# Eight-core sandwich block (recurrent attention layer, then mixture of experts): weights, constants and statistics of the first block loaded and computed in another order

## The chip, the cores and the metric

The kernel runs on all 8 cores of one Trainium2 chip. Each core works on its own two sequences of the batch and the cores exchange nothing. The metric is the device time in microseconds of the slowest core. The median of three runs before the change is 2697.49 us, from 2696.95 to 2703.33 us.

A core has a matrix engine (TensorE, PE in the profile), a vector engine (VectorE, DVE), ScalarE (ACT), GpSimd (POOL) and SyncE (SP). Each runs its own list of instructions in order, and they wait for each other with semaphores. Sixteen DMA engines per core move data. They take work from queues: SP's queue and ScalarE's queue are filled by hardware, GpSimd's queue by software, and only transfers on GpSimd's queue change float32 into bf16 on the way.

## What is computed

```python
def _L0_attn_ref(x, ...):
    h = rmsnorm(x, norm1_w)
    local = causal_depthwise_conv(h, conv_w)          # 7 taps
    decay = jnp.clip(jax.nn.sigmoid(h @ Wdecay + bdecay), 0.05, 0.95)
    gate = jax.nn.sigmoid(h @ Wgate + bgate)
    ...
    state = jnp.cumsum(weighted_updates, axis=1) * cumdecay * state_scale
    mem = (h @ Wk @ M.T) @ Wmem * mem_scale
    combined = jnp.concatenate([local, state, mem], axis=-1) @ Wc + bc
    mixed = x + combined
    h2 = rmsnorm(mixed, norm2_w)
    return mixed + jax.nn.silu(h2 @ Wg) * (h2 @ Wup) @ Wdown

x = x + _layernorm(_L0_attn_ref(_layernorm(x), ...))
x = x + _layernorm(_L0_ffn_ref(_layernorm(x), ...))   # 8 experts, top 2, and a shared expert
```

x is 16 sequences of 2048 rows of 1024 float32 numbers. Wdecay and Wgate are 1024 x 1024.

## The kernel before

A core's two sequences are cut into 8 blocks (F = 0 to 7) of 512 rows, and a block into 4 tiles of 128 rows. The program is written engine by engine, so the order of the instructions on each engine is the order of the code. It has three stages: the recurrent layer over the 8 blocks (the first 620 us or so), its feed-forward part with `Wg`, `Wup` and `Wdown` (to about 2060 us), and the experts. Only the first 120 us are touched, the head of the first stage. There the work of block 0 goes as follows.

SP issues the loads of x tiles 0 to 3 (`load_x`, L391, 512 KB each), then 16 loads of constants (L422), then x tiles 4 to 7, which are the second x block. All the constants raise one semaphore, `consts_in`. GpSimd issues the weights into its software queue: Wdecay and Wgate each in two column halves (L513, L514: the first halves raise `wz_in[0]`, the second `wz_in[1]`), then Wk, Wmem, M and the three parts of Wc. All of them are turned from float32 into bf16 on the way, and all lie in one queue.

DVE waits for all 16 constants, copies the unit matrix to bf16 (`eye_b`, L1056) and scales `n2w` (L1057). It takes the statistics of x tiles 0 to 3 (L1064, L1068). GpSimd turns the variances into factors (L551 to L555), and DVE finishes them (L1078 to L1081). Then DVE builds the 56 diagonal matrices `diags` of the convolution (L1107), each from `eye_f` and a column of `cw_c`. ScalarE writes the normalized rows `hn` (`normed`, L1382).

TensorE waits for `dve_setup`, which counts the 56 diagonals too. It transposes `hn` (`turn_x`, L720), ScalarE writes the result as `hT` (`take_x`, L1391), and after all eight parts of it TensorE begins the loop over the 8 column groups c. In each it makes 8 matmuls with `WdV` and 8 with `WgV` (both L773) and 7 with the diagonals (L783). ScalarE takes the sigmoids (L1424, L1426). DVE runs the recurrence of the group (`decay`, L1088 to L1101), and after every second group also the statistics of one x tile of the next block, so tile 4 after c = 1, tile 5 after c = 3 and so on. TensorE may run up to two groups ahead of DVE. After the loop TensorE works on `WkV` (L791), folds the memory matrices (L744, L753) and, after a wait for `wc_in`, multiplies by Wc (L814).

## Time and profile before

| | us |
|---|---|
| median of three runs | 2697.49 |
| the profiled execution | 2712.05 |
| its span on the slowest core (core 6) | 2710.5 |
| the other cores' spans | 2678.7 to 2704.4 |
| TensorE busy on core 6 | 2493.8 (92% of the span) |

The profile is of one execution, on its slowest core, core 6. The page lists each engine's busy time and cuts the span into 40 slices of 68 us. In the first slice TensorE is busy for one tenth, in nearly all the others for nine tenths or more, and only the last six fall below. Every time in the rows below counts from the start of the span. A wait is shown as idle time ahead of an instruction, with what ended it. A transfer is shown by its issue and by its landing, the time from issue to the last byte.

### The profile page before, as it was taken

What the parts mean: (1) busy time and instruction counts of PE and PEld (TensorE: products, weight loads), DVE (VectorE), ACT (ScalarE), POOL (GpSimd) and SP (SyncE); (2) the same over time, 40 slices, a digit from 0 to 9 for tenths busy, and PEclk for the clock granted to TensorE, in tenths of its full rate; (3) what the DMA queues carried; (4) which work ended last, traced back from release to release, by engine and by line L of the source; (5) the groups of instructions that cost most, each with busy time, mean ns of one, the idle gap of its engine ahead of it and who ended that gap; (6) DMA issues with size and microseconds to landing.
All of it is one profiled execution on the core that took longest, in us unless ns stands there. A gap on an engine that the chain in (4) does not pass through costs nothing.

```text
span 2710.5 us, 36527 instructions; the slowest of 8 cores (2678.7 to 2710.5 us)
## 1 busy us (share of the span) xinstructions
PE 2493.8 (92%) x12409; PEld 1162.6 (43%) x12650; DVE 1069.4 (39%) x1789; ACT 749.1 (28%) x1181; POOL 443.2 (16%) x724
## 2 busy tenths in 40 slices
PE   1999999999999999999999999999998899998753
PEld 0444444444444444444444444444443455444211
DVE  2766666676221413314133251431413231443243
ACT  1545555554210111201112011020111444444221
POOL 2011111000100201101001010010111122444244
PEclk9999999999999999999999999999999999999876
DMA  9488887614874795887978979785675556889776
GB/s 183 80 123 140 140 141 124 112 65 123 195 193 145 238 238 195 238 204 231 215 215 226 219 222 234 236 251 188 237 271 211 197 178 180 239 243 225 221 178 147
DMA packets 183233, 517.83 MB, mean 191 GB/s; under 512 B 48391, under 2 KB 96135, under 8 KB 154000
## 3 DMA queue, kind: packets, MB, share of 16 engines
q1 hardware_dynamic: 92784, 327.92, 38.2%
q0 software_dynamic: 89984, 185.46, 35.3%
q8 instruction: 110, 1.80, 0.3%
q10 hardware_dynamic: 288, 2.10, 0.2%
q14 instruction: 67, 0.55, 0.1%
HBM read 446.58 MB, written 160.43 MB: 224 GB/s over the span
## 4 chain that ended last, share of the span: by engine, by line
PE 76%; DVE 8%; DMA 6%; issue 4%; POOL 2%; ACT 2%; SPq 1%; DVEq 0%; POOLq 0%; ACTq 0%
PE pp L871 32%; PE pp L892 16%; PE pp L814 6%; PE pp L773 5%; PE pp L971 4%; PE pp L995 4%; PE pp L783 2%; DVE cd L1091 1%; DVE st_f L1098 1%; DMA xg<-scr_xn,TOK 1%; PE pp L720 1%; PE pp L953 1%; PE pp L916 1%; DVE bns L1064 1%; PE pp L944 1%
## 5 line engine op out<-in xcount | busy, mean ns | idle before, releaser
L871 PE MATMUL pp<-h2Tin,ring 128*128 128x512 bf16 x4014 | 909.9, 388 | 10.9 <-DVE h2Tin L1173 3.7
L871 PEld LDWEIGHTS pp<-h2Tin,ring 128*128 128x128 bf16 x4096 | 406.9, 99 | 510.1 <-issue 96.0
L1473 ACT ACTIVATE slu<-pp 128x512 f32<-128x512 f32 x256 | 152.9, 597 | 1064.1 <-PE pp L871 1064.0
L892 PE MATMUL pp<-ring,gT 128*128 128x512 bf16 x2001 | 439.8, 379 | 2.6
L1300 DVE TENSOR_TENSOR gT<-slu,pp 128x512 bf16<-128x512 f32 x256 | 176.1, 688 | 583.0 <-PE pp L871 579.9
L892 PEld LDWEIGHTS pp<-ring,gT 128*128 128x128 bf16 x2048 | 199.8, 98 | 239.7
L1314 DVE TENSOR_TENSOR zb<-zb,pp 128x512 f32<-128x512 f32 x64 | 44.0, 688 | 373.8 <-PE pp L892 373.8
L605 POOL TENSOR_SCALAR rz<-mvz 128x1 f32<-128x1 f32 x32 | 7.1, 221 | 923.3 <-DVE mvz L1148 923.3
L971 PE MATMUL pp<-page,xgT 128*128 x620 | 153.4, 391 | 4.6 <-issue 3.2
L995 PE MATMUL pp<-page,hgT 128*128 x617 | 147.3, 379 | 2.7 <-ACT yev L1502 2.2
L773 PE MATMUL pp<-hT,WdV 128*128 128x512 bf16 x502 | 120.4, 379 | 3.1 <-ACT hT L1391 2.6
L773 PE MATMUL pp<-hT,WgV 128*128 128x512 bf16 x500 | 120.3, 379 | 0.6
L814 PE MATMUL pp<-Wc1V,locT 128*128 128x512 bf16 x497 | 113.8, 379 | 7.5 <-ACT kT L1433 5.8
L1331 DVE COPY xgT<-pp 128x1024 bf16<-128x1024 bf16 x78 | 53.8, 690 | 159.5 <-PE pp L953 159.5
L814 PE MATMUL pp<-Wc2V,stT 128*128 128x512 bf16 x503 | 115.1, 379 | 0.5
L595 POOL DMA_INDIRECT xg<-scr_xn,TOK x78 | 78.4, 1005 | 179.0 <-PE pp L953 160.3
L783 PE MATMUL pp<-hT,diags 128*128 128x512 bf16 x439 | 106.8, 379 | 0.5
L1134 DVE SCALAR_TENSOR_TENSOR xr<-pp,NMRc,xr 128x512 f32<-128x512 f32 x64 | 44.5, 746 | 126.6 <-PE pp L814 125.7
L995 PEld LDWEIGHTS pp<-page,hgT 128*128 128x128 bf16 x624 | 61.2, 98 | 77.3 <-issue 6.4
L971 PEld LDWEIGHTS pp<-page,xgT 128*128 128x128 bf16 x624 | 62.5, 100 | 69.1 <-issue 10.4
L916 PE MATMUL pp<-xsL,Ws1L 128*128 128x512 bf16 x126 | 37.8, 466 | 52.4 <-ACT hsT L1486 44.1
L1502 ACT COPY yev<-pp 128x512 f32<-128x512 f32 x156 | 84.2, 596 | 6.1 <-DMA scr_y<-yev 6.0
(195 smaller groups left out, 2478.6 us busy)
## 6 DMA issues: line engine op xcount, KB each, us to landing
ring<-scr_w SPq DMA_DIRECT2D x192, 1024.0 KB, 8.4
scr_y<-yev SPq DMA_DIRECT2D x78, 512.0 KB, 4.3
xr<-x SPq DMA_DIRECT2D x32, 512.0 KB, 8.9
scr_mix<-xr SPq DMA_DIRECT2D x32, 512.0 KB, 3.1
zb<-scr_mix POOLq DMA_DIRECT2D x32, 512.0 KB, 10.4
xb<-x POOLq DMA_DIRECT2D x32, 512.0 KB, 7.8
scr_e<-W POOLq DMA_DIRECT2D x16, 1024.0 KB, 61.4
y<-zb POOLq DMA_DIRECT2D x32, 512.0 KB, 6.7
```

The source lines that it names most:

```text
L595: pool.indirect_dma_start(out=xg[n % NXG][:], out_offset=None, in_=scr_xn[s], in_offset=bass.IndirectOffsetOnAxis(ap=TOK[s][:, n % TJ:n % ...
L773: i = pe.matmul(bank(b0), wv[:, kc, c * P:(c + 1) * P], hT[:, kc, HP:HP + FT], start=(kc == 0), stop=(kc == DC - 1))
L783: i = pe.matmul(bank(4 + c % 2), diags[:, idx * P:(idx + 1) * P], hT[:, c, HP - s:HP + FT - s], start=(s == 0), stop=(s == 6))
L814: i = pe.matmul(half(pt, hh), lhs, half(rhs, hh), start=(kc == 0), stop=(kc == 17))
L871: i = pe.matmul(bank(2 * (fc % 2) + kind), wv[:, kc, (fc % 4) * P:(fc % 4 + 1) * P], src[:, kc, :], start=(kc == 0), stop=(kc == DC - 1))
L892: i = pe.matmul(bank(4 + tt), gT[:, 8 * q + fc, tt * P:(tt + 1) * P], wv[:, fc, :], start=(q == 0 and fc == 0), stop=(q == 3 and fc == 7))
L916: i = pe.matmul(bank(2 + hc % 2), wv[:, kc, hc * P:(hc + 1) * P], src[:, kc, :], start=(kc == 0), stop=(kc == DC - 1))
L971: i = pe.matmul(bank(1), xgT[n % 2][:, kc, :], page[kc][:, bass.ds(v * H, H)], start=False, stop=(kc == DC - 1))
L995: i = pe.matmul(half(pp[2], hh), hgT[:, hc, :], page[8 + 2 * hc + hh][:, bass.ds(v * FT, FT)], start=(hc == 0), stop=(hc == 3))
L1300: v.tensor_mul(gT[:, fc, :], slu[fc % 2][:], bank(2 * (fc % 2) + 1)).then_inc(ff_ready, 1)
L1473: s.activation(slu[fc % 2][:], bank(2 * (fc % 2)), AF.Silu).then_inc(silu_ready, 1)
L1502: s.copy(half(yev[n % 2], hh), half(pp[2], hh)).then_inc(y_copied, 1)
```

## The change

Four things change, all in the head.

- GpSimd loads Wdecay whole and then Wgate whole, in full rows of 1024 numbers, in place of four halves. `wz_in[0]` now tells of Wdecay and `wz_in[1]` of Wgate. TensorE waits for each ahead of the group's matmuls that read it.
- Five constants go by ScalarE's queue: `eye_f` first (its own semaphore `eye_in`), then `cw_c`, `n1w`, `bd_c` and `bg_c` (`cols_in`). The other 11 stay on SP's queue. ScalarE also makes one small activation into `hn` before the first real one.
- DVE waits for `eye_in` alone ahead of the cast and the statistics. The diagonals stay behind the statistics on DVE, but TensorE no longer waits for them ahead of the transposes: it waits for `eye_ready` there, and for the 7 diagonals that a column group needs (`diag_ready`) ahead of that group. The scaling of `n2w` moves behind the diagonals, with the wait for SP's 11 constants.
- SP issues the second x block only after `wz_in[1]`, that is, after Wgate has landed.

On TensorE, at the start of its program, stands before (hn are the normalized rows, hT their transpose):

```order
L720 MATMUL pp<-eye_b,hn 128x128 [waits dve_setup,hn_ready]
L720 MATMUL pp<-eye_b,hn 128x128 x31
L773 MATMUL pp<-hT,WdV 128x512 [waits hT_ready,wz_in0]
L773 MATMUL pp<-hT,WdV 128x512 x7
L773 MATMUL pp<-hT,WgV 128x512 x8
L783 MATMUL pp<-hT,diags 128x512 [waits halo_ready]
```

The same place on TensorE after the change:

```order
L718 MATMUL pp<-eye_b,hn 128x128 [waits eye_ready,hn_ready]
L718 MATMUL pp<-eye_b,hn 128x128 x31
L770 MATMUL pp<-hT,WdV 128x512 [waits hT_ready,wz_in0]
L770 MATMUL pp<-hT,WdV 128x512 x7
L770 MATMUL pp<-hT,WgV 128x512 [waits wz_in1]
L770 MATMUL pp<-hT,WgV 128x512 x7
L781 MATMUL pp<-hT,diags 128x512 [waits halo_ready,diag_ready]
```

No matmul has moved; the diagonals are waited for three steps later, and there is a new wait ahead of the first matmul with WgV.

On SP, the end of the constants and the second x block before:

```order
L422 DMA full<-full_i 128x16
L422 DMA jrow<-jrow_i 128x40
L422 DMA pcol<-pcol_i 128x1
L422 DMA bs1c<-bs_c 128x4
L391 DMA xr<-x 128x1024 x4
```

The same place on SP after the change:

```order
L421 DMA full<-full_i 128x16
L421 DMA jrow<-jrow_i 128x40
L421 DMA pcol<-pcol_i 128x1
L421 DMA bs1c<-bs_c 128x4
L391 DMA xr<-x 128x1024 [waits wz_in1]
L391 DMA xr<-x 128x1024 x3
```

The four loads of the second x block stand in the same place, now behind a wait for Wgate.

```diff
--- before.py
+++ after.py
@@ -305,9 +305,9 @@
 
         pool_own = sem("pool_own"); dve_own = sem("dve_own"); act_own = sem("act_own")
 
-        consts_in = sem("consts_in"); gateW_in = sem("gateW_in"); route_in = sem("route_in")
-        dve_setup = sem("dve_setup")
-        N_SETUP = 1 + 1 + 1 + 1 + 2 + 2 + 1 + DC * 7
+        eye_in = sem("eye_in"); cols_in = sem("cols_in"); consts_in = sem("consts_in"); gateW_in = sem("gateW_in"); route_in = sem("route_in")
+        dve_setup = sem("dve_setup"); eye_ready = sem("eye_ready"); diag_ready = sem("diag_ready")
+        N_SETUP = 1 + 1 + 1 + 1 + 1 + 2
 
         wz_in = [sem(f"wz_in{i}") for i in range(2)]
         wk_in = sem("wk_in"); wmem_in = sem("wmem_in"); wc_in = sem("wc_in")
@@ -415,11 +415,11 @@
 
             for tt in range(TPF):
                 load_x(tt)
-            for dst, src in ((eye_f[:], eye_i), (n1w[:], n1w_i), (n2w[:], n2w_i), (bd_c[:], bd_i),
-                             (bg_c[:], bg_i), (cw_c[:], cw_i), (sscol[:], ss_i),
+            for dst, src in ((n2w[:], n2w_i), (sscol[:], ss_i),
                              (mscol[:], ms_i), (rscol[:], rs_i), (bcb[:], bc_i), (wrev[:, 0], wrev_i),
                              (mask[:], mask_i), (full[:, 0], full_i), (jrow[:, :, 0], jrow_i), (pcol[:], pcol_i), (bs1c[:], bs1_i)):
                 sp.dma_start(out=dst, in_=src).then_inc(consts_in, 16)
+            w.wait_ge(wz_in[1], 16)
             for tt in range(TPF):
                 load_x(TPF + tt)
 
@@ -508,10 +508,8 @@
             w = Waits(pool)
             own = Chain(w, pool_own)
             own.step(pool.memset(neghalf[:], -0.5))
-            for h in range(2):
-                cs = slice(h * FT, (h + 1) * FT)
-                pool.dma_start(out=WdV[:, :, cs], in_=kcn(Wdecay[:, cs])).then_inc(wz_in[h], 16)
-                pool.dma_start(out=WgV[:, :, cs], in_=kcn(Wgate[:, cs])).then_inc(wz_in[h], 16)
+            pool.dma_start(out=WdV[:], in_=kcn(Wdecay)).then_inc(wz_in[0], 16)
+            pool.dma_start(out=WgV[:], in_=kcn(Wgate)).then_inc(wz_in[1], 16)
             pool.dma_start(out=WkV[:], in_=kcn(Wk)).then_inc(wk_in, 16)
             pool.dma_start(out=WmV[:], in_=kcn(Wmem)).then_inc(wmem_in, 16)
             pool.dma_start(out=M_b[:], in_=kcn(M_i)).then_inc(wmem_in, 16)
@@ -756,7 +754,7 @@
                         i.then_inc(Y_acc, 1)
                 w.wait_ge(Y_ready, 4)
 
-            w.wait_ge(dve_setup, N_SETUP)
+            w.wait_ge(eye_ready, 1)
 
 
             turn_x(0)
@@ -766,9 +764,8 @@
                     N = F * DC + c
                     if c >= 2:
                         w.wait_ge(sig_ready, 2 * (N - 1))
-                    if F == 0:
-                        w.wait_ge(wz_in[c // 4], 32)
                     for wv, b0 in ((WdV, 2 * (c % 2)), (WgV, 2 * (c % 2) + 1)):
+                        w.wait_ge(wz_in[b0 % 2], 16)
                         for kc in range(DC):
                             i = pe.matmul(bank(b0), wv[:, kc, c * P:(c + 1) * P], hT[:, kc, HP:HP + FT],
                                           start=(kc == 0), stop=(kc == DC - 1))
@@ -778,6 +775,7 @@
                     elif F > 0:
                         w.wait_ge(mixed_ready, 2 * TPF * F)
                     w.wait_ge(halo_ready, F + 1)
+                    w.wait_ge(diag_ready, 7 * min(F * DC + c + 1, DC))
                     for s in range(7):
                         idx = c * 7 + (6 - s)
                         i = pe.matmul(bank(4 + c % 2), diags[:, idx * P:(idx + 1) * P],
@@ -1052,9 +1050,8 @@
             v.memset(ones_p[:], 1.0).then_inc(dve_setup, 1)
             for i in range(2):
                 v.memset(GF[i][:, :, E:E + 1], 1.0).then_inc(dve_setup, 1)
-            w.wait_ge(consts_in, 16 * 16)
-            v.tensor_copy(eye_b[:], eye_f[:]).then_inc(dve_setup, 1)
-            v.tensor_scalar_mul(n2w[:], n2w[:], float(np.sqrt(D))).then_inc(dve_setup, 1)
+            w.wait_ge(eye_in, 16)
+            v.tensor_copy(eye_b[:], eye_f[:]).then_inc(eye_ready, 1)
 
 
             def row_stats(G):
@@ -1104,8 +1101,9 @@
                 row_stats(tt)
             block_stats(0)
             for idx in range(DC * 7):
+                w.wait_ge(cols_in, 16 * 4)
                 v.tensor_scalar_mul(diags[:, idx * P:(idx + 1) * P], eye_f[:],
-                                    cw_c[:, idx:idx + 1]).then_inc(dve_setup, 1)
+                                    cw_c[:, idx:idx + 1]).then_inc(diag_ready, 1)
             for F in range(NB):
                 if F % NF == 0:
                     own.sync()
@@ -1114,6 +1112,8 @@
                     own.sync()
                 if F == 0:
                     w.wait_ge(dve_setup, N_SETUP)
+                    w.wait_ge(consts_in, 16 * 11)
+                    own.step(v.tensor_scalar_mul(n2w[:], n2w[:], float(np.sqrt(D))))
                 for c in range(DC):
                     decay(F, c)
                     if c % 2 == 1 and F + 1 < NB:
@@ -1394,6 +1394,7 @@
             def scaled_state(F, c):
                 N = F * DC + c
                 w.wait_ge(scan_ready, N + 1)
+                w.wait_ge(consts_in, 16 * 11)
                 if F > 0:
                     w.wait_ge(comb_acc, 2 * TPF * F)
                 s.activation(stT[:, c], st_f[c % 2][:], AF.Identity, scale=sscol[:]).then_inc(st_ready, 1)
@@ -1410,9 +1411,14 @@
                 w.wait_ge(r2_ready, G + 1)
                 s.activation(h2[:, tt], xr[:, G % 8], AF.Identity, scale=R2c[:, G:G + 1]).then_inc(h2_ready, 1)
 
-            w.wait_ge(consts_in, 16 * 16)
-            w.wait_ge(dve_setup, 9)
+            s.dma_start(out=eye_f[:], in_=eye_i).then_inc(eye_in, 16)
+            for dst, src in ((cw_c[:], cw_i), (n1w[:], n1w_i), (bd_c[:], bd_i), (bg_c[:], bg_i)):
+                s.dma_start(out=dst, in_=src).then_inc(cols_in, 16)
+            w.wait_ge(dve_setup, N_SETUP)
+            own.step(s.activation(hn[:, 0, 0:1], zerosF[:, 0:1], AF.Identity, scale=zerosF[:, 0:1]))
+            own.sync()
             normed(0)
+            w.wait_ge(cols_in, 16 * 4)
             take_x(0)
             for F in range(NB):
                 for c in range(DC):
```

## Rows read from the trace of the kernel before

**Rows 1.** Spans and granted clock of the cores, slowest core.
```profile
core 6: 2710.5 us, clock 0.966
```

**Rows 2.** Waits in the first 200 us, core 6: total, times, longest (us).
```profile
PE pp L720 <- DVE diags L1107: 55.1, 1, 55.1
...
DVE eye_b L1056 <- DMA bs1c<-bs_c: 31.9, 1, 31.9
```

**Rows 3.** Timeline of core 6: start us, duration us, engine, line, operation, idle before.
```profile
40.56 0.24 POOL L551 TENSOR_SCALAR ve<-mv 128x4 f32<-128x4 f32 x1 [27.16 <-DVE mv L1068]
...
43.74 0.16 DVE L1081 SCALAR_TENSOR_TENSOR NMSc<-mv,S1c 128x4 f32<-128x4 f32 x1
43.83 11.05 DVE L1107 TENSOR_SCALAR diags<-eye_f,cwcol 128x128 bf16<-128x128 f32 x56
43.98 1.28 ACT L1382 ACT_TABLE_LOAD   x1 [43.98 <-DVE NMSc L1081]
45.28 4.64 ACT L1382 ACTIVATE hn<-xr,NMSc,S1c 128x1024 bf16<-128x1024 f32 x4
...
55.14 3.57 PE L720 MATMUL pp<-eye_b,hn 128*128 128x128 bf16 x32 [55.14 <-DVE diags L1107]
...
61.29 1.89 PE L773 MATMUL pp<-hT,WdV 128*128 128x512 bf16 x8 [2.58 <-ACT hT L1391]
...
63.02 1.89 PE L773 MATMUL pp<-hT,WgV 128*128 128x512 bf16 x8
```

**Rows 4.** Timeline of DVE, core 6, statistics of x tile 4.
```profile
75.64 1.29 DVE L1064 BATCH_NORM_STATS2 bns<-xr 128x6 f32<-128x512 f32 x2
```

**Rows 5.** Chain of waits, core 6, first matmuls with Wc: start, us, what.
```profile
116.57 4.26 PE pp L814 x19
```

**Rows 6.** By tile WdV, its two halves, issued at 1.66 and 3.66.
```profile
DMA to landing us min/median/max: 18.7/29.7/40.7
```

**Rows 7.** By tile WgV, its two halves, issued at 2.75 and 4.52.
```profile
DMA to landing us min/median/max: 27.1/36.7/46.4
```

**Rows 8.** DMA issues: KB each, us to landing; issued at 8.51 and 9.38.
```profile
Wc1V<-Wc POOLq DMA_DIRECT2D x1, 2048.0 KB, 74.3
Wc2V<-Wc POOLq DMA_DIRECT2D x1, 2048.0 KB, 85.7
```

**Rows 9.** By tile xr, issues of 1.1 to 2.5 us (first x block).
```profile
DMA to landing us min/median/max: 4.7/8.3/11.2
```

**Rows 10.** By tile xr, issues of 18.4 to 23.0 us (second x block).
```profile
DMA to landing us min/median/max: 19.3/21.1/21.9
```

**Rows 11.** DMA queues from 33 to 44 us: packets, MB, share of 16 engines.
```profile
q0 software_dynamic: 999, 1.01, 65.4%
q1 hardware_dynamic: 439, 1.54, 43.3%
```

**Rows 12.** Windows, core 6: length, busy time by engine, PEclk, DMA share, GB/s.
```profile
40.00:50.00 10.00, 0.00 (x0) 0.00 (x0) 6.75 (x37) 5.92 (x5) 2.61 (x5) 1.00 1.14 173
50.00:60.00 10.00, 3.57 (x32) 3.34 (x32) 4.91 (x27) 3.70 (x7) 0.00 (x0) 1.00 1.11 159
...
2545.50:2551.10 5.60, 5.60 (x14) 2.02 (x15) 0.00 (x0) 0.69 (x1) 3.12 (x4) 0.50 0.73 222
```

**Rows 13.** Timeline of TensorE on core 1, its first matmuls.
```profile
60.18 3.57 PE L773 MATMUL pp<-hT,WdV 128*128 128x512 bf16 x8 [2.58 <-ACT hT L1391]
63.54 3.12 PE L773 MATMUL pp<-hT,WgV 128*128 128x512 bf16 x8
66.50 1.68 PE L783 MATMUL pp<-hT,diags 128*128 128x512 bf16 x7
```

**Rows 14.** Timeline of TensorE on core 6, restarts after waits.
```profile
2545.49 9.85 PE L916 MATMUL pp<-xsL,Ws1L 128*128 128x512 bf16 x32 [8.20 <-DMA xsL<-scr_xnT]
...
2663.30 5.53 PE L916 MATMUL pp<-xsL,Ws1L 128*128 128x512 bf16 x16 [15.44 <-ACT hsT L1486]
```

## The prediction

> **What bounds the kernel now.** I read the cores first: core 6 is the slowest, and the page is its own [rows 1]. Then the page's slices: TensorE is busy nearly everywhere but in the first slice. So time taken from the head is kept, as long as what follows the head depends on TensorE's own progress, and it does: the casts of the later weights and the later x loads all wait for counts that TensorE's work raises. The question is only by how much TensorE's first long run of matmuls moves forward.
>
> The waits of the head name two causes [rows 2]. TensorE's first instruction waits 55.1 us for the diagonals, and DVE waits 31.9 us for the last constant. The timeline gives the chain [rows 3]: the last constant lands at 34.0, after which DVE takes the statistics of four tiles; GpSimd's part begins at 40.56, DVE's last step ends at 43.9; the diagonals run from 43.83 to 54.88 while ScalarE is done with `hn` at 49.92; the transposes start at 55.14, the matmuls with WdV at 61.29, those with WgV at 63.02. From there TensorE hardly stops. The start of WgV is the point I measure the gain at, because the changed kernel has a new wait just there.
>
> **Part by part.**
>
> *Constants and statistics.* Without the wait for 16 constants DVE begins when `eye_f` and x tile 0 are there. The first x block lands 4.7 to 11.2 us after its issue, so the last tile is there at 2.5 + 11.2 = 13.7 [rows 9]. The five constants on ScalarE's queue now share the DMA engines with these tiles, so I allow 2 us more and say 15.5. The statistics of the last tile take 1.5 us (1.29 for the two halves of a tile [rows 4] and 0.2 to join them), then from 40.56 to 43.9 another 3.4 us, then 6.2 us to the end of `hn` (43.74 to 49.92) less the table load ahead of it, which the small activation takes out of the chain (45.28 - 43.98 = 1.3), then from the transposes to WdV 6.15 us (61.29 - 55.14) and 0.2 us between [rows 3]. In all 15.5 + 1.5 + 3.4 + 4.9 + 0.2 + 6.15: WdV could start at 31.7. `cols_in` is needed by the diagonals at 20.5 and by ScalarE at about 27; its four transfers are small and stand at the front of their queue, so I cost them at nothing, and would have to be over 10 us late before they mattered.
>
> *Diagonals.* They cost DVE the same 11.05 us [rows 3], now from about 20.5 to 31.5. The first seven are wanted after the first WgV group, which is past 40 (below). They are hidden by the wait for the weights; if that cover were gone they would cost nothing either, since seven take 1.4 us and DVE needs less for each group of seven than TensorE for a column group.
>
> *Weights.* This is what is late next. In the kernel before, the second Wdecay half lands at 3.66 + 40.7 = 44.4 [rows 6] and the second Wgate half at 4.52 + 46.4 = 50.9 [rows 7]. Nobody waited for them, since the first halves were enough until c = 4. Now the first WgV matmul waits for all of Wgate, so a column half that could serve at 29.9 (2.75 + 27.1) is given up, and the landing of the whole sets the start. Two things bring that landing forward. First, the second x block no longer shares the engines. From 33 to 44 us the x tiles used 43.3% of 11 us for 1.54 MB [rows 11], so its 2.1 MB used 43.3% x 11 x 2.1 / 1.54 = 6.5 us. Second, the full rows. Wc2V lands 9.38 + 85.7 = 95.1, Wc1V at 8.51 + 74.3 = 82.8 [rows 8]: 12.3 us for 2048 KB in full rows, 6.15 us per 1024 KB. The two last halves land 6.5 us apart for 1024 KB. That saves 0.35 us for each of four, 1.4 us. So Wgate lands at 50.9 - 6.5 - 1.4 = 43.0. The bound from below lets the two weights go alone from where the first x block has landed: 13.7 + 2 x 12.3 = 38.3, as if what they get done before that paid for all the constants. The bound from above is 50.9, where nothing is gained. I take 42.9, close to the first way, because it starts from a landing of this very tile. WgV starts at 43.1; WdV at 31.7 is hidden under it.
>
> *The new wait and the clock.* TensorE now makes 8 matmuls with WdV and then stands for some 8 us ahead of WgV. On core 6 the head shows no slow matmul at all: 8 with WdV take 61.29 to 63.02, 1.73 us [rows 3]. Read from that row, the restart costs nothing. Core 1 shows the other case: its 8 WdV matmuls take 60.18 to 63.54, 3.36 us, and the 8 WgV ones 63.54 to 66.50, 2.96 us, so it ran at half the pace (1.2 GHz, not 2.4) for part of them too, a loss of 1.2 us behind the start of WgV [rows 13]. And on core 6 itself, after waits of 8.20 and 15.44 us [rows 14], 5.6 us went at granted clock 0.50 [rows 12], a loss of 2.8 us, and 16 matmuls took 5.53 us in place of 3.6, a loss of 1.9 us. The nearest rows are these two, so I take 2.4 us, with 0 and 2.8 as ends. The Trainium skill ("TensorE: Matmul & The Clock Gate", section "What's actually happening") says that the throttled state is the default and that activity releases it, which speaks against this change, since it puts a pause in front of the long run. By core 6's own first matmuls the gain would be 2.4 us larger, by this rule it is as I have it; core 1's rows side with the rule.
>
> *Second x block.* It is issued at about 43 on SP, where nothing urgent is queued behind it (the next is the store of block 0's result). Tile 4 is wanted by DVE at 75.64 - 63.02 = 12.6 us after WgV starts [rows 4], so at about 58. Before, tile 4 landed at 18.4 + 19.3 = 37.7 and the last one at 23.0 + 21.6 = 44.6 [rows 10], so one tile per 2.3 us beside the software queue, and the first tile of all took 4.7 us [rows 9]. So tile 4 lands at about 50 and tile 7 before 60, while tiles 5 to 7 are wanted every 10 us or so. I cost it at nothing; the cover is 8 us and more.
>
> *Later weights.* The engines are kept full until Wc2V lands, before and after, and the bytes are the same, so Wc2V lands at 95.1 - 1.4 = 93.7. It is wanted at 116.57 [rows 5] less the gain, so a gain of over 22.8 us can't be had. With 17.5 it is wanted at 99, and costs nothing.
>
> **Sum.** Core 6: 63.02 - 43.1 - 2.4 = 17.5 us. A core that started slowly as core 1 did has the loss of 1.2 us in its time before and started 0.5 us later: 63.54 + 1.2 - 43.1 - 2.4 = 19.2. Which of the two the slowest core is in a timed run is chance, so I take 18.5. Against the profiled execution: 2712.05, of which 1.5 us lie outside the span and stay, to 2693.5. That execution is 14.6 us above the median of the three runs; nothing in the head depends on how long the later stages are, so I take the same gain off the median: 2697.5 - 18.5 = 2679.0.
>
> **Rivals.**
>
> *The weights land no earlier (12%).* If the software queue goes at its own pace, taking the x tiles away frees engines that it can't use. Then Wgate lands at 50.9 as before and the gain is 63.02 - 51.1 - 2.4 = 9.5, so 2688. For it: the queue's packets wait for descriptors that GpSimd's software writes. Against it: its share was 65.4% beside the x tiles [rows 11] and the two together kept the engines full; from 50 to 60 us, with the software queue alone, they were just as full at 1.11 [rows 12].
>
> *Wc becomes the bound (11%).* If Wgate lands near 38.3, the start moves by 24.5 and the gain less the restart would be 22.1; with a cheap restart more. But `wc_in` at 93.7 to 95.1 allows 21.5 to 22.8. Gain 22, so 2675.5.
>
> *DVE holds up the software queue (4%).* The diagonals are now built (20.5 to 31.5) while Wdecay and Wgate are on their way; before, the weights that were wanted early had landed. If DVE's work stopped the queue for its 11.05 us, Wgate would land at 54 and the gain would be 6.5 to 8, so 2690. Before, the same 56 instructions ran from 43.83 to 54.88 beside the same queue and the share of the DMA engines stayed at 1.14 and 1.11 [rows 12]. The Trainium skill ("SBUF — State Buffer", section "SBUF: two separate sides") has such a rule, that a DVE operation in a two-port mode locks GpSimd out and starves its descriptors; this trace does not agree for transfers whose issue instructions are done. By it the time would be 2690.
>
> *The second x block starves (3%), slower.* If its packets, issued last, had to wait until the software queue is empty, tile 4 would land at about 95. DVE wants it at 58, TensorE can run two column groups (46 matmuls of 0.216 us, 9.9 us) past DVE, so TensorE would stop for 27 us; less the gain of 18.5 that is 8.5 slower, 2706. It decides from a landing of tile 4 at 58 + 9.9 + 18.5 = 86 on. Against it: the x tiles of [rows 11] got 43.3% beside the same queue, and landed 21.9 us after issue at the longest with 16 constants ahead of them [rows 10].
>
> *It moves, but other time covers it (4%).* The cores' spans differ with the clock granted later (0.966 on core 6); a worse draw by 10 us would make it look the same.
>
> **How the numbers follow.** The forecast has 66%: 2679.0, its own range 2676 to 2683. The range for 8 in 10 takes in the Wc bound below and the weights that land no earlier above, and 2 us for the spread of the median: 2672 to 2689. A measurement here can tell about 0.3%, 8.1 us, so faster is below 2689.4. Faster: 66 + 11 + most of 12 and a little of the rest, 88%. Same: 8%. Slower: 4%, the starved block and a bad draw.
>
> **What would show it.** In the profile after, TensorE's first WgV matmul should wait some 8 us for WgV, start near 43, and the granted clock or the pace should be half just behind it. The diagonals should stand between 20 and 32. DVE should not wait for an x tile in the column groups. The first matmul with Wc should start near 99 and not wait for a transfer. I would be wrong if WgV starts past 48 (the queue has its own pace), if L814 waits for Wc (I underrate the gain), or if the stages behind the head are longer than before.

## The result, and the profile after

The changed kernel takes 2677.06 us, against 2697.49 us before: a gain of 20.4 us. The ratio is 0.9925, with a 95% interval from 0.9907 to 0.9944, which is 15 to 25 us. The forecast was 2679.0 us, 18.5 us less than before. The profiled execution after the change took 2672.13 us, and its slowest core is core 7. In some executions a whole die runs at a lower clock, and the times and ratios here leave these out; of e6 and e8 below too few are left for a ratio.

The waits of the changed kernel in the first 200 us, core 7 (engine and line waited for, total, times, longest):

```profile
PE pp L718 <- ACT hn L1382: 25.3, 1, 25.3
...
PE pp L770 <- DMA WgV<-Wgate: 8.9, 1, 8.9
DVE n2w L1116 <- DMA bs1c<-bs_c: 8.9, 1, 8.9
...
DVE eye_b L1054 <- DMA eye_f<-eye_i: 3.0, 1, 3.0
```

Both waits of [rows 2] have become shorter. TensorE begins after 25.3 us and not 55.1, and what releases it is the last normalized row, not the diagonals. DVE begins after `eye_f` alone. In their place stands the wait for Wgate, 8.9 us. There is also one on DVE, as long, for the last small constant, `bs1c`.

The timeline of core 7 over the same steps as [rows 3]:

```profile
15.25 1.29 DVE L1061 BATCH_NORM_STATS2 bns<-xr 128x6 f32<-128x512 f32 x2 [2.26 <-DMA xr<-x]
...
17.04 0.23 POOL L549 TENSOR_SCALAR ve<-mv 128x4 f32<-128x4 f32 x1 [5.42 <-DVE mv L1065]
...
20.33 11.06 DVE L1105 TENSOR_SCALAR diags<-eye_f,cwcol 128x128 bf16<-128x128 f32 x56
20.48 4.64 ACT L1382 ACTIVATE hn<-xr,NMSc,S1c 128x1024 bf16<-128x1024 f32 x4 [14.73 <-DVE NMSc L1078]
...
25.27 3.57 PE L718 MATMUL pp<-eye_b,hn 128*128 128x128 bf16 x32 [25.27 <-ACT hn L1382]
...
31.43 3.34 PE L770 MATMUL pp<-hT,WdV 128*128 128x512 bf16 x8 [2.59 <-ACT hT L1391]
...
40.28 0.17 DVE L1116 TENSOR_SCALAR n2w<-n2w 128x8 f32<-128x8 f32 x1 [8.87 <-DMA bs1c<-bs_c]
...
43.69 3.57 PE L770 MATMUL pp<-hT,WgV 128*128 128x512 bf16 x8 [8.91 <-DMA WgV<-Wgate]
...
58.45 1.29 DVE L1061 BATCH_NORM_STATS2 bns<-xr 128x6 f32<-128x512 f32 x2
```

WdV starts at 31.43, 30 us earlier than in [rows 3]. WgV starts at 43.69, 19 us earlier, behind its landing. The eight WgV matmuls take 3.57 us and not 1.89. The WdV matmuls ahead of them are slow too (3.34 us), but the wait for Wgate hides that. The last row is the statistics of x tile 4, without a wait.

The DMA issues of the changed kernel (KB each, us to landing; WgV was issued at 2.75 and Wc2V at 7.64):

```profile
WgV<-Wgate POOLq DMA_DIRECT2D x1, 2048.0 KB, 40.8
...
Wc2V<-Wc POOLq DMA_DIRECT2D x1, 2048.0 KB, 87.2
...
bs1c<-bs_c SPq DMA_DIRECT2D x1, 2.0 KB, 25.7
```

Wgate lands at 43.55 and Wc2V at 94.8. Windows of core 7 (length, busy time of PE, its weight loads, DVE, ACT, POOL, then granted clock, DMA share, GB/s):

```profile
20.00:32.00 12.00, 4.14 (x34) 3.62 (x35) 11.31 (x61) 9.39 (x12) 0.00 (x0) 1.00 1.11 187
...
43.60:48.80 5.20, 5.12 (x14) 1.90 (x15) 0.65 (x2) 0.69 (x1) 0.00 (x0) 0.57 1.13 165
```

From 20 to 32 us DVE builds diagonals for 11 us beside the software queue, and the DMA engines stay as full as in [rows 12]. From 43.6 to 48.8 TensorE's clock is granted at 0.57, behind the pause. The chain of waits ends the head with a row that answers to [rows 5], with no transfer ahead of it:

```profile
99.13 0.24 issue
99.38 10.74 PE pp L812 x49
```

### The profile page after: what moved, and what is told of

It is laid out like the page before. It is cut to its first block, busy times and chain, and to the rows that moved or that the text cites. A ratio compares the mean times of both kernels' runs of the same rounds, so it can differ in the third digit from the quotient of the medians.

```text
span 2670.6 us, 36780 instructions; the slowest of 8 cores (2654.1 to 2670.6 us)
## 1 busy us (share of the span) xinstructions
PE 2489.2 (93%) x12650; PEld 1157.0 (43%) x12650; DVE 1070.4 (40%) x1789; ACT 750.8 (28%) x1182; POOL 440.8 (17%) x722
## 4 chain that ended last, share of the span: by engine, by line
PE 81%; DMA 8%; DVE 4%; issue 3%; POOL 2%; ACT 1%; SPq 1%; DVEq 0%; POOLq 0%; ACTq 0%
PE pp L869 32%; PE pp L890 17%; PE pp L812 8%; PE pp L770 7%; PE pp L969 4%; PE pp L993 3%; PE pp L781 3%; DMA y<-yb 2%; DMA yb<-scr_y,SL 2%; DMA WgV<-Wgate 2%; PE pp L718 1%; PE pp L914 1%; PE pp L951 1%; PE pp L942 1%; SPq L403 1%
## 5 line engine op out<-in xcount | busy, mean ns | idle before, releaser
L869 PE MATMUL pp<-h2Tin,ring 128*128 128x512 bf16 x4096 | 888.4, 379 | 4.7 <-DVE h2Tin L1173 3.7
L869 PEld LDWEIGHTS pp<-h2Tin,ring 128*128 128x128 bf16 x4096 | 400.5, 98 | 488.1 <-issue 8.3
L1088 DVE TENSOR_TENSOR_SCAN cd<-dk,carA,zerosF 128x513 f32<-128x513 f32 x64 | 82.4, 1288 | 6.7
```

Source lines behind the costliest of these rows:

```text
L869: i = pe.matmul(bank(2 * (fc % 2) + kind), wv[:, kc, (fc % 4) * P:(fc % 4 + 1) * P], src[:, kc, :], start=(kc == 0), stop=(kc == DC - 1))
L1088: own.step(v.tensor_tensor_scan(cd[z][:], dk[z][:], zerosF[:], carA[:, c:c + 1], ALU.mult, ALU.add))
```

## Where each kernel stands in the head

Ten more kernels ran. The table gives the mean over the 8 cores of each profiled execution: when the last piece of Wgate lands, when the first matmul with WgV and the first with Wc start, and when the feed-forward part starts. The last column is the ratio of times to the kernel before with its 95% interval. The intervals reach some 4 to 16 us each way, so most of these kernels are told apart by the trace alone. How far a trace can do it is shown by kernels that have the same program up to the first matmul with Wc. In the changed kernel, e4 and e6 Wgate lands at 43.5, 43.8 and 43.8, in e3 and e5 at 44.2 and 44.9, but in e1 and e9 at 51.2 and 49.1, with WgV at 38.1 and 36.3. So a difference of up to 2 us between two rows can be the difference of two executions.

| kernel | Wgate lands | WgV starts | Wc starts | feed-forward starts | ratio |
|---|---|---|---|---|---|
| before | 49.2 | 63.0 | 117.1 | 694.4 | 1 |
| changed | 43.5 | 43.6 | 99.7 | 676.5 | 0.9925 (0.9907 to 0.9944) |
| e1, halves, x early | 51.2 | 38.1 | 96.5 | 675.9 | 0.9931 (0.9904 to 0.9957) |
| e2, whole, x early | 46.1 | 46.2 | 102.3 | 679.1 | 0.9952 (0.9916 to 0.9989) |
| e3, halves, x later | 44.2 | 34.7 | 96.9 | 674.2 | 0.9924 (0.9900 to 0.9948) |
| e4, pause filled | 43.8 | 44.0 | 97.8 | 674.5 | 0.9922 (0.9898 to 0.9947) |
| e5, e3 and two tiles ahead | 44.9 | 35.1 | 96.3 | 673.3 | 0.9933 (0.9906 to 0.9960) |
| e6, changed and two tiles ahead | 43.8 | 43.9 | 99.4 | 676.0 | none |
| e7, weights and x only | 41.2 | 73.8 | 127.9 | 705.0 | 1.0031 (1.0017 to 1.0045) |
| e8, x ahead of constants | 48.8 | 48.9 | 104.8 | 681.4 | none |
| e9, e1 and two tiles ahead | 49.1 | 36.3 | 90.1 | 667.2 | 0.9881 (0.9842 to 0.9920) |
| e10, x after first halves | 50.3 | 34.5 | 88.5 | 665.6 | 0.9881 (0.9823 to 0.9940) |

On this mean over the cores the change moves the first Wc matmul by 17.4 us and the feed-forward part by 17.9. The measured 20.4 has 17.9 inside its interval; the 2.5 us between them are not explained. They don't come from taking the slowest core, since the mean of the eight cores' spans falls by 20.7 us (from 2684.8, measured in the next round, to 2664.1). The spans of the profile before can't be set against those after core by core, because cores 4 to 7 had 25 to 28 short stretches at a granted clock of 0.81 each in that execution and no core had one after. The head lies ahead of all of them.

## Experiments

### Is it the constants, the rows or the x block?

**e1**: of the change only the constants and the statistics are left.

```diff
-            w.wait_ge(wz_in[1], 16)
             for tt in range(TPF):
                 load_x(TPF + tt)
-            pool.dma_start(out=WdV[:], in_=kcn(Wdecay)).then_inc(wz_in[0], 16)
-            pool.dma_start(out=WgV[:], in_=kcn(Wgate)).then_inc(wz_in[1], 16)
+            for h in range(2):
+                cs = slice(h * FT, (h + 1) * FT)
+                pool.dma_start(out=WdV[:, :, cs], in_=kcn(Wdecay[:, cs])).then_inc(wz_in[h], 16)
+                pool.dma_start(out=WgV[:, :, cs], in_=kcn(Wgate[:, cs])).then_inc(wz_in[h], 16)
-                        w.wait_ge(wz_in[b0 % 2], 16)
+                        if F == 0:
+                            w.wait_ge(wz_in[c // 4], 32)
```

> The changed kernel with Wdecay and Wgate again in column halves and the second x block again issued at once: of the change only the constants on ScalarE's queue and the statistics ahead of the diagonals are left. Theory 1 (the landing of whole Wgate is what holds the changed kernel back): the first halves land by about 30, so WgV follows WdV without a pause and starts near 34.8, not 43.7; the next late thing is Wc, wanted at 34.8 + 54 = 89 and landed at 95 to 96, so the first matmul with Wc waits 6 to 7 us and starts near 96, 3 us earlier than in the changed kernel: 2674. Theory 2 (full rows and the later x block carry the gain): the weights land late again and this kernel loses 6 us or more against the changed one, 2683 or above.

Measured: WgV starts at 38.1 and not at 34.8, since TensorE waits ahead of WdV for the first halves, 3.7 us on core 1 and 6.9 us on the mean of the cores. Wc starts at 96.5, as theory 1 had it. But the feed-forward part starts only 0.6 us earlier than in the changed kernel, and the ratio, 0.9931, is the same within the interval. The timeline of TensorE in e1, core 1, tells why:

```profile
75.69 1.89 PE L791 MATMUL pp<-hT,WkV 128*128 128x512 bf16 x8
78.40 1.91 PE L743 MATMUL pp<-M_b,WmV 128*128 128x256 bf16 x16 [0.82 <-ACT kT L1441]
81.41 7.07 PE L752 MATMUL pp<-Wc3V,XT 128*128 128x512 bf16 x32 [1.09 <-ACT XT L1446]
95.94 5.93 PE L814 MATMUL pp<-Wc1V,locT 128*128 128x512 bf16 x16 [7.46 <-DMA Wc2V<-Wc]
```

TensorE waits 7.46 us for Wc2V here, the longest such wait of the eight cores (4.1 to 7.5, 5.2 on the mean), and then the 16 matmuls take 5.93 us where 3.61 are usual: 2.3 us go to the half clock behind the pause, about as much as behind the wait for Wgate in the changed kernel. So what e1 keeps of the change brings the whole gain, and theory 2 falls. It keeps three things together, the constants on ScalarE's queue, the statistics that no longer wait for the other 11, and the later wait for the diagonals; no run takes these apart.

**e2**: the changed kernel, second x block at once.

```diff
-            w.wait_ge(wz_in[1], 16)
             for tt in range(TPF):
                 load_x(TPF + tt)
```

> The changed kernel with the second x block issued at once, as before the change. Theory 1 (x tiles and weights share the engines): Wgate lands 6.5 us later, near 50, WgV starts there, and the run takes 2683.5. Theory 2 (the software queue keeps its own pace): Wgate lands near 43.5 as in the changed kernel, and the run takes 2677.

Measured: Wgate lands at 46.1, 2.6 us later than in the changed kernel (2.3 us later than in e4 and e6). That is neither theory's number: not 6.5, and not nothing. **e3** is the same comparison with column halves:

```diff
-            w.wait_ge(wz_in[1], 16)
+            w.wait_ge(wz_in[1], 32)
             for tt in range(TPF):
                 load_x(TPF + tt)
```

(and the halves of e1).

> The changed kernel with the weights in column halves, and the second x block still issued after the last weight half has landed. Theory 1: WgV starts near 34.8; the x block is issued near 45 and its tile 4 lands near 51, wanted by DVE at 34.8 + 14.5 = 49, so DVE waits about 2 us, covered by the two column groups that TensorE may run ahead; Wc lands near 95 and sets the start of its matmuls, so the time is that of the kernel with only the constants moved, 2674. Theory 2 (a late x block costs its wait in full): 2 to 4 us slower than that, 2676 to 2678.

Measured: the last half of Wgate lands at 44.2, against 51.2 in e1: here the x block costs 7.0 us, near the 6.5 worked out from [rows 11]. The same comparison between e5 and e9 below, which differ in the same way, gives 4.2 us. So the x block costs more beside halves than beside full rows. The landings give the reason. With the x block early the last of the 11 small constants lands at 30.1 with halves (e1) and at 40.7 with full rows (e2), and the x block stands behind the constants on SP's queue. In e2, core 3, the issues (KB each, us to landing; `bs1c` was issued at 15 or so):

```profile
WgV<-Wgate POOLq DMA_DIRECT2D x1, 2048.0 KB, 44.4
bs1c<-bs_c SPq DMA_DIRECT2D x1, 2.0 KB, 27.2
```

From the first of the 11 constants to the last it takes 23.3 us in e2 and 15.7 in e1. The number of packets tells why. Here are the two queues from 16 to 30 us, first in e1 and then in e2, both on core 3 (q0 is GpSimd's queue with the weights, q1 SP's; packets, MB, share of 16 engines):

```profile
q0 software_dynamic: 1336, 1.34, 65.6%
q1 hardware_dynamic: 1340, 1.63, 43.5%
...
q0 software_dynamic: 908, 1.83, 85.0%
q1 hardware_dynamic: 909, 0.58, 18.8%
```

While both queues have work, they move the same number of packets, whatever the size of each: SP's queue gets one packet through for each packet of weights. A packet of weights holds 1 KB in halves and 2 KB in full rows, and by the shares above it takes an engine 110 ns or 210 ns. So beside full rows SP's queue advances more slowly, by 909 packets in place of 1340. On each of the other cores of both traces the two counts are as close. In e2 x tiles 4 to 7 landed from 44 to 51, so most of the block moved after Wgate was in.

As to e3's own question: DVE waited for x tile 4, 5.1 us on core 0, and not 2.

```profile
55.15 1.29 DVE L1064 BATCH_NORM_STATS2 bns<-xr 128x6 f32<-128x512 f32 x2 [5.12 <-DMA xr<-x]
```

The feed-forward part still starts 1.7 us earlier than in e1, which is no more than two executions can differ by. Neither this nor the times can tell theory 1 from 2 here.

**e8** puts the x block ahead of the constants, to test that reason.

```diff
             for tt in range(TPF):
                 load_x(tt)
+            for tt in range(TPF):
+                load_x(TPF + tt)
             for dst, src in ((n2w[:], n2w_i), (sscol[:], ss_i),
 ...
-            w.wait_ge(wz_in[1], 16)
-            for tt in range(TPF):
-                load_x(TPF + tt)
```

> The changed kernel with the second x block issued by SP right behind the first one and ahead of the 11 constants, with no wait. Theory 1 (with the x block issued early but behind the constants, Wgate landed only 2.6 us later than in the changed kernel, not 6.5, because the constants held the x block back until 41 us): here the x tiles 4 to 7 land by about 30, all inside the weights' time, and Wgate lands 6 to 7 us later than in the changed kernel, near 50; WgV starts there. Theory 2 (in full rows the weights lose less to x tiles whatever their time): Wgate lands near 46 again.

Measured: the last x tile lands at 30.1 and Wgate at 48.8, 5.3 us later than in the changed kernel, and TensorE waits for it (core 1):

```profile
49.26 3.57 PE L769 MATMUL pp<-hT,WgV 128*128 128x512 bf16 x8 [11.89 <-DMA WgV<-Wgate]
```

That is nearer to theory 1 (6 to 7 us) than to theory 2. The same x block costs Wgate 2.6 us behind the constants and 5.3 us ahead of them, from one execution of each.

### What do the weights' part and the later x block do alone?

**e7**: the kernel before, with whole weights and the later x block.

```diff
-            for h in range(2):
-                cs = slice(h * FT, (h + 1) * FT)
-                pool.dma_start(out=WdV[:, :, cs], in_=kcn(Wdecay[:, cs])).then_inc(wz_in[h], 16)
-                pool.dma_start(out=WgV[:, :, cs], in_=kcn(Wgate[:, cs])).then_inc(wz_in[h], 16)
+            pool.dma_start(out=WdV[:], in_=kcn(Wdecay)).then_inc(wz_in[0], 16)
+            pool.dma_start(out=WgV[:], in_=kcn(Wgate)).then_inc(wz_in[1], 16)
...
+                        w.wait_ge(wz_in[b0 % 2], 16)
...
+            w.wait_ge(wz_in[1], 16)
             for tt in range(TPF):
                 load_x(TPF + tt)
```

> The kernel before with the weights whole in full rows and the second x block issued after Wgate has landed; constants, statistics and diagonals as before. Theory 1 (the weights were never waited for before the change): WdV starts at 60 and WgV at 63 as before, the first Wc matmul at 117, and the time is that of the kernel before within 2 us. Theory 2 (full rows and free DMA engines carry part of the gain by themselves): 5 us or more faster than before.

Measured: both theories miss. WgV starts at 73.8, 10.8 us later than before, and the kernel is slower than before (1.0031, from 1.0017 to 1.0045, some 8 us). The waits of e7, core 2:

```profile
PE pp L719 <- DVE diags L1105: 64.6, 1, 64.6
...
DVE eye_b L1054 <- DMA bs1c<-bs_c: 41.4, 1, 41.4
```

These are the two waits of [rows 2], each 9.5 us longer. The last of the 16 small constants lands at 43.4 on the mean, and at 32.8 before: beside full rows the constants come slower, as in e2, and in this kernel everything waits for them. So Wgate lands 8.0 us earlier than before (41.2) and it is a loss. The parts of the change don't add up: this one costs 10.8 us of the head alone, and goes unnoticed only once DVE no longer waits for the constants.

### The pause ahead of WgV

**e4**: the changed kernel with 32 matmuls in the pause. Their result is not used.

```diff
                         i.then_inc(zz_acc, 1)
+                        if F == 0 and c == 0 and wv is WdV:
+                            for _ in range(32):
+                                pe.matmul(bank(7), WdV[:, 0, 0:P], hT[:, 0, HP:HP + FT], start=True, stop=True)
```

> The changed kernel with 32 more matmuls of 512 columns with WdV, into a bank that nobody reads then, behind the first group with WdV and ahead of the wait for WgV; their result is not used. Theory 1 (the pause ahead of WgV leaves TensorE at half its clock afterwards): the first 8 WgV matmuls start 0.216 us apart and not 0.43, the stretch from the start of WgV to the first matmul with WkV takes 38.0 us and not 40.1, and the run takes 2675. Theory 2 (the slow matmuls have another cause, such as the transfers): no change, 2677; if the extra matmuls outlast the wait, up to 2 us slower.

Measured, timeline of TensorE in e4, core 3:

```profile
33.12 3.12 PE L770 MATMUL pp<-hT,WdV 128*128 128x512 bf16 x8 [2.68 <-ACT hT L1394]
36.02 7.57 PE L775 MATMUL pp<-hT,WdV 128*128 128x512 bf16 x32
43.43 1.89 PE L770 MATMUL pp<-hT,WgV 128*128 128x512 bf16 x8
```

The WgV matmuls now take 1.89 us. From the first of them to the first with WkV it takes 38.0 us on seven of the eight cores (39.7 on core 0), and 40.05 to 40.9, 40.5 on the mean, in the changed kernel. The feed-forward part starts 2.0 us earlier. Theory 1 holds: the restart costs 2.5 us, and work in the pause takes it away. Where the added work ends ahead of the landing the rows differ: on core 0 it leaves a pause of 2.1 us and the WgV matmuls are slow again (2.66 us), on core 5 it leaves 2.3 us and they are not (1.89). In the kernel before the same stretch takes 38.55 us on the mean, since some of its cores begin at half the clock (as core 1 in [rows 13]), so against the kernel before the pause costs 2.0 us. The time itself, 2674.9, can't be told from 2677.1.

### What is late next

**e5**: e3, and in block 0 the first ten Wc steps of tiles 0 and 1 ahead of the last eight, with a semaphore of its own for Wc2V.

```diff
-            pool.dma_start(out=Wc2V[:], in_=kcn(Wc[D:2 * D, :])).then_inc(wc_in, 16)
+            pool.dma_start(out=Wc2V[:], in_=kcn(Wc[D:2 * D, :])).then_inc(wc2_in, 16)
...
-                    w.wait_ge(wc_in, 32)
+                    w.wait_ge(wc_in, 16)
...
+                if F == 0:
+                    for tt in range(2):
+                        comb(tt, range(10))
+                    for tt in range(2):
+                        comb(tt, range(10, 18))
```

(`comb(tt, steps)` is the loop body of before for one tile, with a wait for `wc2_in` ahead of step 10.)

> The kernel with column halves and the later second x block, and in block 0 also another order of the Wc products: the first ten of the eighteen steps (Wc1 and the folded memory) for tiles 0 and 1, then the last eight (Wc2) for both, with a semaphore of its own for Wc2. Theory 1 (what is left of the head is the wait for Wc2, landed at 96, behind which TensorE also starts at half its clock): Wc1 is there at 85 and wanted at 89, Wc2 wanted at 89 + 8.6 = 97.6, so neither is waited for. The feed-forward part starts near 666, 8 us earlier than in the kernel without the new order (674) and 10 earlier than in the changed kernel (676.5); 2666 to 2668. Theory 2 (something else, such as the statistics of x tiles 4 to 7 or the scaled states, ends as late as Wc2): the start of the feed-forward part moves by 2 us or less, 2673 to 2675.

Measured: the first Wc matmul starts at 96.3 and the feed-forward part at 673.3, which is theory 2: within 1 us of e3. The timeline of TensorE, core 7:

```profile
75.07 3.62 PE L792 MATMUL pp<-hT,WkV 128*128 128x512 bf16 x16
81.92 3.34 PE L744 MATMUL pp<-M_b,WmV 128*128 128x256 bf16 x16 [3.23 <-ACT kT L1454]
87.76 8.75 PE L753 MATMUL pp<-Wc3V,XT 128*128 128x512 bf16 x32 [2.51 <-ACT XT L1459]
97.56 3.61 PE L816 MATMUL pp<-Wc1V,locT 128*128 128x512 bf16 x16 [1.04 <-ACT YV L1463]
```

From WkV on no transfer is waited for. The pauses of 3.23 and 2.51 us are waits for ScalarE, which itself waits for DVE, and DVE had lost 5.9 us to x tile 4. The pauses also slow TensorE down again (3.34 and 8.75 us where e1 shows 1.91 and 7.07).

**e6**: the same new order in the changed kernel, with the semaphore of e5 for Wc2V, as a control.

```diff
...
+                if F == 0:
+                    for tt in range(2):
+                        comb(tt, range(10))
+                    for tt in range(2):
+                        comb(tt, range(10, 18))
```

> The changed kernel, untouched but for the new order of the Wc products in block 0 (first ten steps of tiles 0 and 1, then the last eight of both). In the changed kernel the first Wc matmul doesn't wait for Wc (start 99.4, landing 95). Theory 1: the order gives nothing here, 2677, the feed-forward part starts at 676.5 as in the changed kernel. Theory 2 (the new order is worth something by itself, by taking waits for the states away): 2 us or more faster.

Measured: Wc at 99.4 and the feed-forward part at 676.0, as in the changed kernel (99.7 and 676.5). The order is worth nothing where Wc isn't waited for.

**e9**: the new order with halves and the x block at once (the edits of e1 and e5).

```diff
-            w.wait_ge(wz_in[1], 16)
...
+                    w.wait_ge(wc_in, 16)
...
+                if F == 0:
+                    for tt in range(2):
+                        comb(tt, range(10))
+                    for tt in range(2):
+                        comb(tt, range(10, 18))
```

> Column halves, the second x block issued at once, and in block 0 the first ten Wc steps of tiles 0 and 1 ahead of the last eight of both. Theory 1 (two things were late at once in the kernels tried: with the x block issued early Wc2V, with it issued late x tile 4, for which DVE waited 5.9 us and fell behind): here x tile 4 is there at about 33 and Wc2V, landed at 96, is wanted at 92.2 + 8.6 = 101. Neither is waited for, the first Wc matmul starts at 92.2 on the cores' mean, not 96 to 97, and the feed-forward part near 669, 7 us earlier than in the changed kernel; 2670. Theory 2 (DVE is behind anyway, since it needs 11.3 us for two column groups and TensorE 9.9): the first Wc matmul starts at 95 or later again and the feed-forward part near 673.

Measured, timeline of TensorE, core 1:

```profile
83.09 7.07 PE L752 MATMUL pp<-Wc3V,XT 128*128 128x512 bf16 x32 [1.09 <-ACT XT L1458]
91.19 3.61 PE L815 MATMUL pp<-Wc1V,locT 128*128 128x512 bf16 x16 [1.04 <-ACT YV L1462]
94.64 1.03 PE L815 MATMUL pp<-YV,kT 128*128 128x512 bf16 x4
95.51 3.62 PE L815 MATMUL pp<-Wc1V,locT 128*128 128x512 bf16 x16
98.96 1.03 PE L815 MATMUL pp<-YV,kT 128*128 128x512 bf16 x4
99.82 7.07 PE L815 MATMUL pp<-Wc2V,stT 128*128 128x512 bf16 x32
```

Wc2V, landed at 94.8, is wanted at 98.7 on the mean and is there. The first Wc matmul starts at 90.1, the feed-forward part at 667.2, 9.3 us earlier than in the changed kernel; 7 were expected. The 2 us more are about what WgV starts earlier than in e1 (36.3 and 38.1), whose program is the same up to there. The ratio is 0.9881. Theory 1 holds: DVE's own pace was not the bound.

**e10**: e9 with the x block issued behind the first halves.

```diff
+            w.wait_ge(wz_in[0], 32)
             for tt in range(TPF):
                 load_x(TPF + tt)
```

> As the kernel with halves, early x block and two tiles ahead, but the second x block is issued when the first halves of both weights have landed (near 32). Theory 1: the first WgV matmul starts at 34.7, 3.4 us earlier than with the x block issued at once (38.1), tile 4 lands at 41 to 43 and is wanted at 49, so DVE doesn't wait; the first Wc matmul starts near 89, Wc2V is wanted at 97.5 and is there at 96; the feed-forward part starts near 666 and the run takes 2667. Theory 2 (DVE behind anyway): the feed-forward part near 672, 2673.

Measured: WgV starts at 34.5 and the feed-forward part at 665.6, 1.6 us earlier than in e9, as expected to half a microsecond. But 1.6 us is within what two executions differ by, and the ratio is again 0.9881, so nothing here tells e10 from e9.

Both ratios lie 0.0044 below that of the changed kernel, 12 us, but the intervals overlap, that of e9 at its edge (0.9920 and 0.9907) and that of e10 nearly whole. The mean of the eight cores' spans is steadier than the slowest core. It is 2649.2 to 2653.4 in the five executions of e9, 2647.5 to 2657.8 in the four of e10 and 2662.9 to 2665.5 in the four of the changed kernel, while the kernel before has 2682.2 on the mean beside e9 and e10 and 2684.8 in the round of e1. So both beat the changed kernel, by some 10 us.

## Why the prediction was right, and where it was not

**The chain of the head.** WdV was forecast at 31.7 and started at 31.43. The links come out as they were worked out: the last x tile lands at 2.5 + 12.7 = 15.2 (15.5), the diagonals begin at 20.33 (20.5), and they are hidden under the wait for the weights. The last of the four transfers of `cols_in` landed at 3.3 + 14.1 = 17.4 on core 7, 3 us ahead of the diagonals, so it cost nothing, as forecast, but with a cover of 3 us and not of over 10.

**What is late next.** The wait for Wgate took the place of the diagonals, as forecast, with 8.9 us for some 8, and WgV started at 43.69 on core 7 and 43.6 on the mean for 43.1. The weights did not keep the landing of before, so the first rival falls: Wgate landed at 43.5 on the mean of the cores and not at 49.2.

**The sum behind that landing was mis-sized in its terms, and this is the step that failed.** "Taking the x block away" was put at 6.5 us. In the changed kernel it brings 2.6 (e2), and only with halves as much as was forecast (7.0 between e3 and e1, 4.2 between e5 and e9). "Full rows" was put at 1.4 us. With the x block later it brings 0.7 (44.2 against 43.5), and with the x block early 5.1 (e1 at 51.2, e2 at 46.1) or 3.0 (e9 at 49.1), most of it because beside full rows SP's queue advances more slowly, which holds the constants back and the x block with them. From the kernel before the landing moved by 5.7 us on the mean where 7.9 were forecast. That the landing itself was so close is partly luck: the sum started from core 6, where the kernel before landed at 50.9, 1.7 us later than on the mean, and this made up for most of the 2.2 us that the two terms were too large. The prediction priced the two as if each had its price whatever the other did, and it has no term for the 11 constants that stay on SP's queue. They were the ones to suffer: in the changed kernel the last one lands at 40.5, 8 us later than before and only 3 us ahead of WgV, and in e7, where all the rest waits for the constants, the head loses 10.8 us.

**The pause and the clock.** 2.4 us forecast, 2.5 measured on the mean of the cores (2.1 on core 7) against the full clock, and 2.0 against the kernel before, whose slow starts the prediction counts apart for a core such as core 1. Core 6's own first matmuls, which cost nothing, were the wrong row to go by; the rows of core 1 and of the later waits were the right ones.

**The second x block.** Tile 4 landed at 52.6 on core 7 and was wanted at 58.45, so it cost nothing, as forecast. The landing was put at about 50 and the cover at 8 us or more; it is 6. In e3 and e5, where TensorE is 9 us further ahead, DVE waited for it, 5.1 us on core 0 of e3 and 5.9 us on core 7 of e5.

**Wc.** Forecast: Wc2V at 93.7, wanted at 99. Measured on core 7: 94.8 and 99.38. The second rival (Wc becomes the bound) did not come, but e1 shows it some 5 us away: with WgV at 38.1 TensorE waits for Wc2V, 5.2 us on the mean of the cores.

**The other rivals.** DVE did not hold up the software queue: with 11.31 us of DVE work from 20 to 32 us the DMA share was 1.11. All the weights had been issued by 9 us. This speaks for this kernel alone: no run shows whether the instructions that build the diagonals use the two-port mode that the prediction speaks of, so neither its rows nor these test that rule. The x block did not starve: tile 4 landed 9.0 us after its issue.

**The sum.** Forecast for the head 17.5 to 19.2; measured 17.4 at the first Wc matmul and 17.9 at the feed-forward part, the lower end. Forecast for the time 18.5; measured 20.4 (15 to 25), of which 2.5 us stand in no term of the sum. What the prediction did not see is that the weights' half of the change has no part in the gain: with the constants moved alone (e1) the head is as short.

## What to carry to other kernels

Where several parts of a change share queues, each part's price holds only beside the others: run each alone as well as all together. Here one part brings the whole gain, and another alone makes the kernel 8 us slower. When the first wait of a head is gone, list what is wanted next with its landing and its due time, and move the due times (smaller pieces first, products that need late data last) before moving the loads; that brought another 9 us of the head (e9). In the changed kernel the pauses of 6.5 to 10.8 us ahead of WgV cost TensorE 2.0 to 2.9 us more than their length.

## What the runs showed that was not expected

- Small packets suffer from large packets on another queue, because the two queues move the same number of packets (1340 and 1336, or 909 and 908). The 16 constants on SP's queue, some 700 KB in all, of which `bcb` has 512, ended at 32.8 us beside weights in 1024-byte writes and at 43.4 beside the same weights in 2048-byte writes (e7).
- The half clock came back behind pauses in the middle of the head as well: after 7.46 us of waiting for Wc2V (e1), 16 matmuls took 5.93 us in place of 3.61.
